# Layer 2 of a recommendation tower with samples on the partitions, and layer 3 as a sum of products on VectorE

**Profiler page.** One profiled execution on the slowest core, in us unless ns is written; L12 is line 12 of the kernel. 1 busy time (PEld: TensorE's weight loads), 2 busy tenths in 40 slices (PEclk: granted clock), 3 DMA queues, 4 the chain that ended last, 5 costly groups with the idle time before them and its releaser, 6 DMA issues.

```text
span 110.9 us, 2498 instructions
## 1 busy us (share of the span) xinstructions
PE 102.9 (93%) x706; PEld 90.1 (81%) x706; DVE 82.4 (74%) x224; ACT 89.7 (81%) x212; POOL 71.1 (64%) x77
## 2 busy tenths in 40 slices
PE   5959999999999999998897999989999899969892
PEld 5937777786877658798897999889999799969791
DVE  6399969998999993378999768694864963799211
ACT  5399999999999999479989999782997874799232
POOL 2778777777777777777777677777777677100000
DMA  2994464737283639871121112111121112100000
GB/s 44 270 250 133 152 169 118 222 82 209 68 234 54 212 84 250 326 228 54 54 66 48 54 48 67 53 51 54 55 69 51 48 47 71 30 0 0 0 0 1
DMA packets 6131, 11.17 MB, mean 101 GB/s; under 512 B 2308, under 2 KB 3589, under 8 KB 6118
## 3 DMA queue, kind: packets, MB, share of 16 engines
q1 hardware_dynamic: 3830, 6.35, 19.4%
q0 software_dynamic: 2272, 4.66, 15.6%
q10 hardware_dynamic: 16, 0.02, 0.0%
HBM read 11.01 MB, written 0.00 MB: 99 GB/s over the span
## 4 chain that ended last, share of the span: by engine, by line
PE 41%; ACT 32%; DVE 19%; issue 6%; ACTq 0%; DVEq 0%
PE ps_g L491 13%; DVE z L284 11%; ACT distance L694 11%; PE ps_m L512 9%; ACT onehot L699 8%; ACT hi L679 6%; ACT z L284 6%; PE ps_m L535 5%; PE ps_t L468 4%; PE ps_m L431 3%; PE ps_t L408 3%; DVE onehot L625 3%; DVE z L597 2%; PE ps_m L505 2%; PE ps_t L512 1%
## 5 line engine op out<-in xcount | busy, mean ns | idle before, releaser
L397 POOL DMA_INDIRECT rows<-streamed_table_dram,row_numbers x47 | 45.7, 972 | 14.3 <-issue 14.3
L284 DVE COPY z<-ps_g 32x56 f32<-32x56 f32 x128 | 33.2, 260 | 12.0 <-PE ps_g L491 10.3
L284 ACT COPY z<-ps_g 32x56 f32<-32x56 f32 x128 | 33.4, 261 | 7.3 <-PE ps_g L491 5.6
L491 PE MATMUL ps_g<-xt 128*128 128x112 f32 x256 | 31.4, 277 | 1.8 <-ACT xt L260 0.8
L491 PEld LDWEIGHTS ps_g<-xt 128*128 128x128 f32 x256 | 29.7, 192 | 3.1 <-issue 2.3
L625 DVE TENSOR_TENSOR onehot<-ps_g,codes_sb 125x1024 fp32r<-125x1024 f32 (+1 forms) x16 | 23.0, 1477 | 1.9 <-PE ps_g L413 1.9
L431 PE MATMUL ps_m<-onehot,hi 125*128 125x512 f32 x64 | 18.7, 419 | 1.3 <-ACT hi L679 1.1
L379 POOL DMA_INDIRECT rows<-streamed_table_dram,row_numbers x16 | 16.4, 1028 | 4.9 <-issue 4.9
L431 PEld LDWEIGHTS ps_m<-onehot,hi 125*128 125x128 f32 x64 | 10.9, 188 | 7.0 <-ACT hi L679 2.0
L694 ACT ACTIVATE distance<-ps_g,codes_sb 125x512 f32<-125x512 f32 x24 | 14.8, 697 | 2.1 <-PE ps_g L413 1.7
L431 PE MATMUL ps_m<-onehot,lo 125*128 125x512 f32 x64 | 15.9, 390 | 0.0
(11 more groups left out here) (48 smaller groups left out, 80.2 us busy)
## 6 DMA issues: line engine op xcount, KB each, us to landing
table<-tbl_dram SPq DMA_DIRECT2D x8, 448.0 KB
rows<-streamed_table_dram SPq DMA_DIRECT2D x128, 0.5 KB
rows<-streamed_table_dram,row_numbers POOLq DMA_INDIRECT x63, 2.5
w1p_sb<-w_pairs_dram SPq DMA_DIRECT2D x1, 768.0 KB, 6.5
w_sb<-w_dram SPq DMA_DIRECT2D x1, 512.0 KB
table<-tbl_dram SPq DMA_DIRECT2D x8, 52.0 KB
rows<-r_dense_x_dram SPq DMA_DIRECT2D x1, 256.0 KB, 5.6
w1d_sb<-w_dense_dram SPq DMA_DIRECT2D x1, 256.0 KB, 2.8
```

Source lines behind the costliest of these rows:

```text
L284: last = copy(dst, src)
L397: pool.indirect_dma_start(out=rows[:, t, FIRST_STREAMED + at, :], out_offset=None, in_=streamed_table, in_offset=bass.IndirectOffsetOnAxis ...
L491: last = pe.matmul(ps_g[:, n % 2, g // GPB, at:at + GROUP * COLS], vectors[:, b * ROWS:b * ROWS + P], xt[:, b:b + GROUP, 0:COLS], start=Tr ...
```

**Starting point.**

- median of 3 runs: 114.33 us (113.19 to 114.54)
- the profiled execution's own time: 113.0 us
- its span: 110.9 us
- TensorE busy: 102.9 us, 93%
- ScalarE busy: 89.7 us, 81%
- VectorE busy: 82.4 us, 74%
- GpSimd busy: 71.1 us, 64%
- granted TensorE clock, as a share of the full one: 1.0

**Task.**

```python
combined = jnp.concatenate([sparse_x, dense_x[:, None, :]], axis=1)   # [512, 27, 128]
interact = jnp.einsum('bfd,bgd->bfg', combined, combined)
z = interact[:, TRIU_I, TRIU_J]                                       # [512, 351]
h = jnp.concatenate([z, r_dense_x], axis=1)                           # [512, 479]
h = jnp.maximum(h @ W_top1 + b_top1, 0.0)                             # 512 wide
h = jnp.maximum(h @ W_top2 + b_top2, 0.0)                             # 256 wide
y = h @ W_top3                                                        # [512, 1]
```

**Patch.** Layer 2 takes `h1` as the stationary operand and all 256 columns of its weights as the moving one, so samples lie on the partitions and a tile needs four matmuls of 256 columns where it had eight of 128. Layer 3's matmuls are gone. VectorE adds the bias (broadcast over the partitions by the host) and then takes the maximum with zero, the product with `w3` and the sum in one instruction, which leaves a column of `y`. For the last tile the bias enters PSUM by a product with a row of ones ahead of the last Gram unit, and so do two of that tile's four dense products. ScalarE no longer takes part in layers 2 and 3. The store is now two: three columns of `y`, and then the last one, each from 128 partitions. `w3` and `b2` grow from 1 KB each to 128 KB each.

```diff
@@ ORDER
-         ("layer 2", 0), ("turn", 12), ("gram", 7), ("layer 3", 0), ("gram", 8), ("dense", 1), ("pairs a", 1), ("turn", 13),
-         ("gram", 9), ("pairs b", 1), ("turn", 14), ("gram", 10), ("layer 2", 1), ("turn", 15), ("turn", 16), ("gram", 11),
-         ("layer 3", 1), ("gram", 12), ("dense", 2), ("turn", 17), ("pairs a", 2), ("pairs b", 2), ("turn", 18),
-         ("gram", 13), ("gram", 14), ("turn", 19), ("gram", 15), ("dense", 3), ("layer 2", 2),
-         ("pairs", 3), ("layer 2", 3), ("layer 3", 2), ("layer 3", 3))
+         ("layer 2", 0), ("turn", 12), ("gram", 7),  ("gram", 8), ("dense", 1), ("pairs a", 1), ("turn", 13),
+         ("gram", 9), ("pairs b", 1), ("turn", 14), ("gram", 10), ("layer 2", 1), ("turn", 15), ("turn", 16), ("gram", 11),  ("gram", 12), ("dense", 2), ("turn", 17), ("pairs a", 2), ("pairs b", 2), ("turn", 18),
+         ("gram", 13), ("gram", 14), ("turn", 19), ("bias 2", 3), ("dense a", 3), ("gram", 15), ("dense b", 3), ("layer 2", 2),
+         ("pairs", 3), ("layer 2", 3))
...
-        def l2_block(t, m):
-
-            return ps_g[:, 0, m, 2 * P:3 * P] if t == LAST - 1 else ps_m[:, m, 2 * P:3 * P]
...
+        def l2_block(t):
+
+            return ps_g[:, 0, 0, 0:H2] if t == LAST - 1 else ps_m[:, t // LAST, BANK - H2:BANK]
...
-            sp.wait_ge(y_dve, TILES - 1)
-            sp.wait_ge(y_act, 1)
-            sp.dma_start(out, y[:]).then_inc(y_stored, 16)
-            sp.wait_ge(y_stored, 16)
+            sp.wait_ge(y_dve, LAST)
+            sp.dma_start(out[0, 0:LAST * P].rearrange("(p t) -> p t", t=LAST), y[:, 0:LAST]).then_inc(y_stored, 16)
+            sp.wait_ge(y_dve, TILES)
+            sp.dma_start(out[0, LAST * P:BATCH].rearrange("(p t) -> p t", t=1), y[:, LAST:TILES]).then_inc(y_stored, 16)
+            sp.wait_ge(y_stored, 32)
...
-            def layer_3(t):
-
-                for m in range(N2):
-                    pe.wait_ge(h2_act, t * N2 + m + 1)
-                    last = pe.matmul(l3_row(t), w3_sb[:, m:m + 1], h2[:, t // LAST, m, :],
-                                     start=(m == 0), stop=(m == N2 - 1))
-                last.then_inc(l3_done, 1)
...
-                    pe.wait_ge(h2_act, min(t, LAST - 1) * N2)
                     pe.wait_ge(y_dve, min(t, LAST - 1))
-                for n in range(N1):
+                    pe.wait_ge(h1_dve, t * 2)
+                    pe.wait_ge(h1_act, t * 2)
+                for n in blocks:
...
                 pe.wait_ge(h1_dve, (t + 1) * 2)
-                for m in range(N2):
-                    for n in L2_ORDER:
-                        if m == 0 and n % 2:
-                            pe.wait_ge(h1_act, t * 2 + n // 2 + 1)
-                        last = pe.matmul(l2_block(t, m), w2_sb[:, n, m * P:(m + 1) * P],
-                                         h1[:, n, :], start=(n == 0), stop=(n == L2_ORDER[-1]))
-                    last.then_inc(l2_done, 1)
-
-            pe.wait_ge(h2_zeroed, 1)
+                if t == LAST:
+                    pe.wait_ge(h1_act, t * 2 + 1)
+                for n in L2_ORDER:
+                    if n % 2:
+                        pe.wait_ge(h1_act, t * 2 + n // 2 + 1)
+                    last = pe.matmul(l2_block(t), h1[:, n, :], w2_sb[:, n, :],
+                                     start=(t < LAST and n == 0), stop=(n == L2_ORDER[-1]), skip_group_check=True)
+                last.then_inc(l2_done, 1)
+
+            def add_bias_2(t):
+
+                pe.wait_ge(ones_set, 1)
+                pe.wait_ge(biases_landed, 32)
+                pe.wait_ge(h1_act, t * 2)
+                pe.matmul(l2_block(t), ones[:], b2_sb[0:1, :], start=True, stop=False, skip_group_check=True)
...
-            def move_y(t):
-
-                dve.wait_ge(l3_done, t + 1)
-                dve.tensor_copy(y_of(t), l3_of(t)).then_inc(y_dve, 1)
-
-            dve.memset(h2[:, 0], 0.0).then_inc(h2_zeroed, 1)
+            def layers_2_and_3_out(t):
+
+                if t == 0:
+                    dve.wait_ge(w23_landed, 32)
+                dve.wait_ge(l2_done, t + 1)
+                summed = l2_block(t)
+                if t < LAST:
+                    dve.tensor_tensor(h2[:], l2_block(t), b2_sb[:], ALU.add).then_inc(h2_dve, 1)
+                    dve.wait_ge(h2_dve, t + 1)
+                    summed = h2[:]
+                dve.scalar_tensor_tensor(products[:], summed, 0.0, w3_sb[:], ALU.max, ALU.mult,
+                                         accum_out=y[:, t:t + 1]).then_inc(y_dve, 1)
...
-            def layer_2_out(t):
-
-                for m in range(N2):
-                    act.wait_ge(l2_done, t * N2 + m + 1)
-                    act.activation(h2[:, t // LAST, m, :], l2_block(t, m), ACT.Relu, bias=b2_sb[:, m:m + 1]).then_inc(h2_act, 1)
...
-        "w3": np.asarray(inputs["W_top3"]).reshape(N2, P).T,
+        "w3": np.broadcast_to(np.asarray(inputs["W_top3"]).reshape(1, H2), (P, H2)),
...
-        "b2": np.asarray(inputs["b_top2"]).reshape(N2, P).T,
+        "b2": np.broadcast_to(np.asarray(inputs["b_top2"]).reshape(1, H2), (P, H2)),
```

More of the change, by code:

```diff
@@ L173, in build @@
         w2_sb = sb("w2_sb", [P, N1, H2])
-        w3_sb = sb("w3_sb", [P, N2])
+        w3_sb = sb("w3_sb", [P, H2])
         b1_sb = sb("b1_sb", [P, N1])
-        b2_sb = sb("b2_sb", [P, N2])
+        b2_sb = sb("b2_sb", [P, H2])
         h1 = sb("h1", [P, N1, P])
-        h2 = sb("h2", [P, 2, N2, P])
-        y = sb("y", [1, BATCH])
+        zeros = sb("zeros", [P, 2 * P])
+        ones = sb("ones", [1, P])
+        h2 = sb("h2", [P, H2])
+        products = sb("products", [P, H2])
+        y = sb("y", [P, TILES])
         ident = sb("ident", [P, P])
@@ L215, in build @@
         ident_zeroed = sem("ident_zeroed")
-        h2_zeroed = sem("h2_zeroed")
+        zeroed = sem("zeroed")
         ident_ready = sem("ident_ready")
@@ L230, in build @@
         l2_done = sem("l2_done")
-        h2_act = sem("h2_act")
-        l3_done = sem("l3_done")
+        ones_set = sem("ones_set")
+        h2_dve = sem("h2_dve")
         y_dve = sem("y_dve")
-        y_act = sem("y_act")
         y_stored = sem("y_stored")
@@ L293, in opens_bank @@
         def opens_bank(t, n):
-            return t == TILES - 1 or n < 2
+            return n != 1 if t == LAST else n < 2
         def l1_finished(t, n):
             return t * N1 + (n + 1 if t == TILES - 1 else 2 + n % 2 * 2)
-        def l2_block(t, m):
-            return ps_g[:, 0, m, 2 * P:3 * P] if t == LAST - 1 else ps_m[:, m, 2 * P:3 * P]
[L305 to L315, removed]
+        def l2_block(t):
+            return ps_g[:, 0, 0, 0:H2] if t == LAST - 1 else ps_m[:, t // LAST, BANK - H2:BANK]
         block = ctx.enter_context(nc.Block())
@@ L407, in warm_up @@
                 for _ in range(products):
-                    pe.matmul(ps_t[:, 0, 0:P], h2[:, 0, 0, :], h2[:, 0, 1, :], start=True, stop=True)
+                    pe.matmul(ps_t[:, 0, 0:P], zeros[:, 0:P], zeros[:, P:2 * P], start=True, stop=True)
             def spread_ids(i):
@@ L493, in gram, with layer_1_dense @@
                 last.then_inc(gram_done, 1)
-            def layer_1_dense(t):
+            def layer_1_dense(t, blocks):
                 if t == 0:
@@ L530, in layer_2 @@
                 pe.wait_ge(h1_dve, (t + 1) * 2)
-                for m in range(N2):
-                    for n in L2_ORDER:
-                        if m == 0 and n % 2:
-                            pe.wait_ge(h1_act, t * 2 + n // 2 + 1)
-                        last = pe.matmul(l2_block(t, m), w2_sb[:, n, m * P:(m + 1) * P],
-                                         h1[:, n, :], start=(n == 0), stop=(n == L2_ORDER[-1]))
-                    last.then_inc(l2_done, 1)
-            pe.wait_ge(h2_zeroed, 1)
+                if t == LAST:
[11 more added lines that the diff above has]
+                pe.matmul(l2_block(t), ones[:], b2_sb[0:1, :], start=True, stop=False, skip_group_check=True)
+            pe.wait_ge(zeroed, 1)
             warm_up(WARM_UP[0])
@@ L559, in _ @@
                 elif step == "dense":
-                    layer_1_dense(i)
+                    layer_1_dense(i, range(N1))
+                elif step == "dense a":
+                    layer_1_dense(i, range(2))
+                elif step == "dense b":
+                    layer_1_dense(i, range(2, N1))
                 elif step == "pairs":
@@ L569, in _ @@
                 else:
-                    layer_3(i)
+                    add_bias_2(i)
         @block.vector
@@ L602, in fold @@
                 take(slice(0, 1), slice(1, 2), slice(6, 7)).then_inc(folded, 1)
-            def move_y(t):
-                dve.wait_ge(l3_done, t + 1)
-                dve.tensor_copy(y_of(t), l3_of(t)).then_inc(y_dve, 1)
-            dve.memset(h2[:, 0], 0.0).then_inc(h2_zeroed, 1)
+            def layers_2_and_3_out(t):
[9 more added lines that the diff above has]
+                                         accum_out=y[:, t:t + 1]).then_inc(y_dve, 1)
```

(14 more changed lines are left out.)

**After the run.** Slower: a run takes 4.5% more time than it did.

The changed kernel took 118.44 us (median of 5 runs, 118.28 to 118.79). The kernel before took 114.33 us. The ratio is 1.0446, with a 95% interval of 1.0397 to 1.0495, so the change is slower by 4 to 5%. The kernel before ran five times: 112.92, 113.19, 114.33, 114.54 and 566.98 us. The last is left out of the ratio but not of the median of 114.33, so the ratio is not the quotient of the two medians.

The account below looks back on a forecast made before the run. The prediction took the gather to bound the stretch until the last transposes, then one chain from Gram to store; -0.2 - 1.0 + 0.6 = -0.6 us on 114.33 gave 113.6 us, range 112.5 to 114.9.

Parts of the forecast that it names:

- The middle of the kernel: Stretch up to the last transposes: TensorE gains some 2 us, the gather takes nearly all back, leaving -0.2 us.
- the one that was named: GpSimd's last gather, issued at 93.72 us, rows landing 2.4 us later, taken to bound the kernel until the last transposes.
- The tail's computation: Last layer 2 to end of y's copy: 3.38 us before, 2.35 forecast (1.85 matmuls, 0.5 VectorE), so -1.0 us.
- Bias and dense products ahead of the last Gram: They fill 0.85 us of TensorE's wait for ScalarE's copy; VectorE reaches that Gram late anyway, so about nothing gained.
- The store, forecast at +0.6 us: End of kernel: 128 pieces of 4 bytes put at 2.1 us against 1.5 for one row of 2 KB.
- The sum of -0.6 us: Whole kernel: -0.2 - 1.0 + 0.6 = -0.6 us, set on 114.33 us.
- four layer 3 records: Layer 3 matmul records removed per tile for the first three batch tiles, put at 0.53 us of TensorE.
- a way to the other side: In the tail, scattered store or fused sum costs 1.5 us more, time near 115.2 us; no chance of its own given.

**Why the prediction was wrong.**

The kernel was forecast at 113.6 us, within 112.5 to 114.9, and took 118.44 us. The main cause of the slower time is the last store: 128 outputs written from 128 partitions as pieces of 4 bytes that lie side by side in 512 bytes of device memory. It took 8.07 us from its issue to the end of the span, where one row of 2 KB had taken 1.52 us. With both stores made into rows, filled from weight tiles in place of `y`, and all else of the change kept, the kernel took 111.96 us, a ratio of 0.9894 (0.9844 to 0.9943) to the kernel before. With such a store, carrying a column of a bias, and the other outputs as a row behind it, put into the kernel before in place of its own store, that kernel rose from 113.19 to 120.07 us.

Point by point:

- **The middle of the kernel, forecast at -0.2 us.** The saved TensorE time was to be given back to the gather. It was: the last transposes but one, which had not waited for gathered rows, now waited 1.93 us for them and began at 92.67 us instead of 92.49. So a gather did bound this stretch, but not the one that was named. The last gather held nothing here, as its transposes show no wait; the gather that held TensorE was issued at 90.20 and landed at 92.63. The last layer 2 started 0.13 us later, which is within the 0.2 to 0.3 us by which kernels with unchanged computation differ there. The small gain did not come.
- **The tail's computation, forecast at -1.0 us.** From the start of the last layer 2 to the end of `y` pass 2.40 us (106.10 to 108.50) where it was 3.38. The eight matmul records of 256 columns took 1.93 us (forecast 1.85), the product with `w3` and its sum 0.43 us (forecast 0.5). Right.
- **Bias and dense products ahead of the last Gram, forecast at about nothing.** They filled time from 97.25 us on. The last Gram started 0.38 us later, at 98.43 instead of 98.05, and the last layer 2 still only 0.13 us later. This part was not tried alone.
- **The store, forecast at +0.6 us.** This is the step that failed. I put 128 pieces of 4 bytes at 2.1 us in place of 1.5, with no row to take the price of such a store from. The DMA engines are indeed done with the packets at 109.59 us, 1.1 us after the issue. What I left out is the time from the last packet to the last completion signal, at 116.24 us, and that it depends on the addresses. From issue to end the store measured 8.07 us, so the term was +6.55 and not +0.6.

The terms as measured give +0.13 - 0.98 + 6.55 = +5.70 us, the growth of the span from 110.9 to 116.6.

Two smaller things were off as well. The sum of -0.6 us was read from an execution of 113.0 us but set on a median of 114.33, which gives 113.7 and not 113.6; on the two chips of the experiments the kernel before took 113.14 and 113.19 us, so that base was about 1 us high. And four layer 3 records take 0.60 us in the timeline, not 0.53. Neither bears on the miss.

The prediction named a way to the other side: the scattered store, or the fused product and sum on VectorE, costs 1.5 us more than put down, and the time ends near 115.2 us. The fused pass did not (0.43 us). The store did, but by 5.95 us, so this rival too was 4.4 us short in its price.

The rivals fell one by one. With the first store left out the last one landed in 7.8 us, so no store ahead of it held it up. With the same 128 pieces of 4 bytes at a pitch of 16 bytes it landed in 1.8 us and the kernel took 112.69 us, so neither the number nor the size of the pieces is enough. At a pitch of 8 bytes it landed in 2.6 us, at 512 bytes in 1.4, in one run each and into a scratch tensor.

The Trainium skill, in "DMA: Bandwidth & Descriptors", section "Specifications", says that below 512 bytes the DMA engine reads, changes and writes back. Pieces that share a stretch of memory would then have to take turns, which agrees with the order of 7.7, 2.6, 1.8 and 1.4 us; but pieces of 4 bytes at a pitch of 512 bytes are below that size too and cost only 1.78 us to the end against 1.49 for a row. The same page's section "Anatomy of one DMA — SWDGE (gpsimd) path", written for DMAs that GpSimd issues where this one is issued by SyncE, says that the completion waits for the target memory to confirm the last byte and that this is most of a fixed cost of about 2.0 us. The trace agrees in that the wait stands behind the last packet; it does not agree with the size, as this store of 0.5 KB landed in 7.7 us, and the measurement decides.

What stays open: which part makes close writes wait for each other, how wide the stretch is within which they do, and whether the writes that meet come from one DMA engine or from several. The traces show that the delay lies between the last packet and the landing, that it falls with the pitch, and that the sixteen signals of a landing come spread out, over 4.5 us at a pitch of 4 bytes and over 0.6 us at 16. That the writes finish one by one fits this, but no run shows it. Pieces of 12 bytes do not fit one simple rule with those of 4: 128 of them, which also touch, landed in 2.4 to 2.8 us in three kernels, and at a pitch of 16 bytes they took 2.6 us, no less. They were written while the engines still worked, and no run varied them alone.

**What to carry to other kernels.**

A result that ends with one value on each partition can be dear to write out as single floats side by side in device memory: here the layout saved 0.98 us of computation and lost 6.55 us in a store that nothing hides. Before a layout is chosen for the last stage, price the last store by its addresses, not only by its packets, from issue to landing; if pieces must be small, spread them (with the four samples of a partition side by side in memory, the last store landed in 1.8 us instead of 7.7), or have an engine bring them into one row first (not tried here). And a saving ahead of a gather may be none: here the TensorE time that was saved came back as a wait of 1.93 us for gathered rows. Look for every gather's landing, and not the last one's alone, before adding up the gains.

**What the runs showed of the hardware that was not expected.**

- The landing of 128 writes of 4 bytes to device memory depends on their pitch: 7.7 us at 4 bytes, 2.6 at 8, 1.8 at 16, 1.4 at 512, while the DMA engines show their packets for no more than about 1 us in the change and at 16 bytes alike (8 and 512 bytes in one run each).
- The sixteen signals of one landing can come far apart: over 4.5 us at a pitch of 4 bytes, over 0.6 us at 16, for stores whose packets all lie within 0.2 us.
- A smaller store can be slower than a larger one from the same partitions: 0.5 KB in pieces of 4 bytes landed in 7.7 us, 1.5 KB in pieces of 12 bytes in 2.4 us.
- The slow store did not need the one ahead of it for this: with that one left out it landed in 7.8 us.
